# A causal mask moved from TensorE matmuls to VectorE additions in PSUM

### What is the reference?

```python
scores = jnp.einsum('bhqd,bhkd->bhqk', qh, kh) / np.sqrt(HD).astype(np.float32)
causal = jnp.tril(jnp.ones((s, s), bool))
scores = jnp.where(causal, scores, -jnp.inf)
attn = jax.nn.softmax(scores, axis=-1)
out = jnp.einsum('bhqk,bhkd->bhqd', attn, vh)
```

### What does the change do?

The mask matmuls are dropped, and with them their repeated halves of identity and mask and the copies that made them. One bf16 mask of 128 x 128 is kept. In front of the maxima VectorE adds it in PSUM to the diagonal block of each row block, for both heads at once: four additions per pair, and a wait for them before the maxima. The load of the expert biases, which later take the mask's place in SBUF, waits for the last addition.

```diff
@@ scores, on TensorE
-                if blk == 3:
-                    free(at)
-                    products(masked=False)
-                    masks(3, 3 * P, 1, first=False)
-                    free((n, 2))
-                    masks(2, 2 * P, 1, first=True)
-                elif blk == 2:
-                    products(masked=True)
-                else:
-                    free(at)
-                    products(masked=False)
-                    masks(1, P, 2, first=False)
+                if at in before_in_slot:
+                    w.wait_ge(s_exp, (*before_in_slot[at], 1))
+                first_row, last_row = ROWS_OF[blk][0], ROWS_OF[blk][-1]
+                for i in ROWS_OF[blk]:
+                    col, width = SCORE_COL[i], (i + 1) * P
+                    n_cols = max(width, MIN_COLS)
+                    for term, (qq, kk) in enumerate(split3(q[n % 2], k[n % 2])):
                         for odd in range(2):
+                            mine, last = slice(HD * odd, HD * odd + HD), i == last_row and term == 2
+                            m = pe.matmul(bank_pair[:, odd, col:col + n_cols], qq[mine, i * P:(i + 1) * P], kk[mine, 0:n_cols],
+                                          start=(term == 0 and i == first_row), stop=last, skip_group_check=True)
+                            if last:
+                                m.then_inc(s_pe.of((n, blk, odd)), 1)
@@ soften, on VectorE
                 w.wait_ge(s_exp, (n - 2, 1, 1), n >= 2)
-                w.wait_ge(s_pe, (n, blk, 1))
+                for odd in range(2):
+                    w.wait_ge(s_pe, (n, blk, odd))
+                own_block = causal.rearrange("p (i c) -> p i c", i=1).broadcast_to([P, 2, P])
+                for i in ROWS_OF[blk]:
+                    part = SB[slot[at]][:, :, SCORE_COL[i] + i * P:SCORE_COL[i] + (i + 1) * P]
+                    m = dve.tensor_tensor(part, part, own_block, op=ALU.add)
+                m.then_inc(s_masked.of(at), 1)
+                w.wait_ge(s_masked, at)
                 for i in ROWS_OF[blk]:
                     m = dve.tensor_reduce(nmax[n % 2][:, i, :], SB[slot[at]][:, :, SCORE_COL[i]:SCORE_COL[i] + (i + 1) * P],
                                           AX.X, ALU.max, negate=True)
@@ load_b1, on SyncE
+                w.wait_ge(s_masked, (B * PAIRS - 1, 1))
                 sp.dma_start(kept.b1T, d['b1T']).then_inc(b1_in.of(0), 16)
```

More of the change, by code:

```diff
@@ L126, in __init__ @@
         self.bits = sb("bits", [P, 6, P], BF16)
-        self.ident_of, self.mask_of, self.tri, self.onesb = (self.bits[:, at, :] for at in (slice(0, 2), slice(2, 4), 4, 5))
+        self.mask, self.tri, self.onesb = (self.bits[:, at, :] for at in (3, 4, 5))
         self.ebase = sb("ebase", [P, E])
@@ L434, in first_attention @@
         ones, half = sb("ones", [P, 2]), sb("half", [P, N_TILES])
-        identb, maskb = sb("identb", [P, P], BF16), sb("maskb", [P, P], BF16)
         b2, b2_hi = sb("b2", [P, D]), sb("b2_hi", [P, D], F32R)
@@ L488, in first_attention @@
         b2_zero, b2_in = signal("b2_zero", [0]), landed("b2_in", range(len(GATE_AT)))
-        b2_ready, halves_set = signal("b2_ready", ["cast", "hi", "lo"]), signal("halves_set", [0])
-        mask_set, bq_scaled, bo_added = signal("mask_set", ["fill", "identb", "maskb"]), signal("bq_scaled", [0]), signal("bo_added", [0])
+        b2_ready = signal("b2_ready", ["cast", "hi", "lo"])
+        mask_set, bq_scaled, bo_added = signal("mask_set", ["fill", "set"]), signal("bq_scaled", [0]), signal("bo_added", [0])
         x_of = lambda b: x_in[b % X_BUFS] if b < B else ahead.x1_0
@@ L859, in get_b2_ready, with scale_bq @@
                 dve.tensor_tensor(ahead.b2s[lo_rows, :], b2[lo_rows], f32(b2_hi[lo_rows]), op=sub).then_inc(b2_ready.of("lo"), 1)
[L861 to L868, removed]
+            def scale_bq():
                 w.wait_ge(small_in, "rb")
@@ L918, in vector @@
                 if b == 2:
-                    repeat_halves()
+                    scale_bq()
                 if done >= 0:
@@ L983, in gpsimd @@
             pool.memset(b2[:], 0.0).then_inc(b2_zero.of(0), 1)
-            for tile, fill in ((identb, 0.0), (maskb, 0.0), (ahead.tri, 1.0), (ahead.onesb, 1.0)):
-                i = pool.memset(tile[:], fill)
+            for tile, fill in ((ahead.mask, 0.0), (ahead.tri, 1.0), (ahead.onesb, 1.0)):
+                i = pool.memset(tile, fill)
             i.then_inc(mask_set.of("fill"), 1)
             w.wait_ge(mask_set, "fill")
[L988 to L991, removed]
+            pool.affine_select(out=ahead.mask, in_=ahead.mask, compare_op=ALU.is_ge, fill=NEG, base=0,
+                               pattern=[[-1, P]], channel_multiplier=1).then_inc(mask_set.of("set"), 1)
             pool.affine_select(out=ahead.tri[:], in_=ahead.tri[:], compare_op=ALU.is_ge, fill=0.0, base=-1,
@@ L1165, in cross_attention @@
         bqT, bkT, bvT, bo, rw, rb = ahead.bqT, ahead.bkT, ahead.bvT, ahead.bo, ahead.rw, ahead.rb
-        ident_of, mask_of, tri, onesb = ahead.ident_of, ahead.mask_of, ahead.tri, ahead.onesb
+        causal, tri, onesb = ahead.mask, ahead.tri, ahead.onesb
         ebase, probs, sentinel, number = ahead.ebase, ahead.probs, ahead.sentinel, ahead.number
@@ L1236, in cross_attention @@
         s_max, s_inv, s_norm = (signal(n, of_scores) for n in ("s_max", "s_inv", "s_norm"))
+        s_masked = signal("s_masked", of_scores)
         t_pe, t_ev = signal("t_pe", turns), signal("t_ev", turns)
@@ L1381, in tensor @@
                 bank_pair = SB[slot[at]]
[L1383 to L1397, removed]
@@ L1399, in masks @@
-                def masks(to, first_col, blocks_, first):
-                    for half in range(2):
-                        for odd in range(2):
[L1402 to L1408, removed]
```

### What does the profiler show before the change?

The page is one execution under the profiler, slowest core; times in us unless marked ns, Lnnn a source line. Parts: engine busy times, 40 slices in busy tenths (PEclk is TensorE's granted clock), DMA queues, the critical chain, the costliest instruction groups (busy, mean ns, idle before and its releaser), DMA issues.

```text
span 1540.0 us, 34263 instructions
## 1 busy us (share of the span) xinstructions
PE 1487.2 (97%) x11627; PEld 1244.0 (81%) x11627; DVE 1125.0 (73%) x2738; ACT 1060.1 (69%) x2712; POOL 481.5 (31%) x403
## 2 busy tenths in 40 slices
PE   5999999999999999999999999997999999999997
PEld 4989777777777777777777776775999999999997
DVE  6888776678677677777777777777989666766664
ACT  5777576676676677667667667666876767777675
POOL 3344100001302202203203203104467754546476
PEclk9999999999999999999999999999999999999999
DMA  4231690280770860850921202026778877777785
GB/s 112 82 97 56 206 249 2 62 229 16 224 212 23 240 189 27 257 167 34 273 72 50 95 2 70 31 98 211 174 168 214 206 187 178 173 189 176 192 195 81
DMA packets 163354, 212.40 MB, mean 138 GB/s; under 512 B 16576, under 2 KB 125424, under 8 KB 163184
## 3 DMA queue, kind: packets, MB, share of 16 engines
q1 hardware_dynamic: 136176, 173.56, 38.2%
q0 software_dynamic: 26736, 36.65, 12.4%
q10 hardware_dynamic: 272, 0.00, 0.0%
HBM read 88.27 MB, written 121.90 MB: 136 GB/s over the span
## 4 chain that ended last, share of the span: by engine, by line
PE 74%; ACT 13%; DVE 9%; issue 3%; DMA 0%; POOL 0%; DVEq 0%; ACTq 0%; POOLq 0%
PE ex_Y L2023 12%; PE ex_H L2003 11%; PE xa_work L1361 7%; PE xa_S L1394 6%; PE xa_work L1442 6%; PE xa_work L1459 6%; PE xa_work L1430 6%; ACT xa_prob L1541 6%; PE xa_work L1372 5%; ACT xa_probT L1555 3%; PE a_work L579 3%; DVE xa_nmax L1669 2%; PE ex_X L1979 2%; DVE xa_prob L1681 2%; PE a_work L657 2%
## 5 line engine op out<-in xcount | busy, mean ns | idle before, releaser
L1541 ACT ACTIVATE xa_prob<-xa_S,xa_nmax 128x512 f32<-128x512 f32 (+3 forms) x512 | 266.4, 536 | 110.9 <-DVE xa_nmax L1669 110.0
L2023 PE MATMUL ex_Y<-experts_w_hi,ex_hT 128*128 x1144 | 215.8, 280 | 1.2 <-DVE ex_hT L2114 1.1
L2003 PE MATMUL ex_H<-ex_xT,ex_w 128*128 128x256 f32 x1536 | 199.3, 286 | 0.7 <-DVE ex_xT L2110 0.4
L1669 DVE TENSOR_REDUCE xa_nmax<-xa_S 128x2 f32<-128x1024 f32 (+3 forms) x256 | 197.8, 814 | 1.9 <-PE xa_S L1405 1.9
L1555 ACT ACTIVATE xa_probT<-xa_work 128x512 f32<-128x512 f32 x256 | 139.7, 603 | 82.8 <-PE xa_work L1430 73.3
L1855 POOL DMA_INDIRECT expert_rows<-kept_xn,kept_rows x112 | 112.6, 1005 | 260.1 <-DVE xa_prob L1681 217.9
L2003 PEld LDWEIGHTS ex_H<-ex_xT,ex_w 128*128 128x128 f32 x1536 | 187.7, 191 | 1.2 <-issue 1.2
L2023 PEld LDWEIGHTS ex_Y<-experts_w_hi,ex_hT 128*128 128x128 f32 x1144 | 180.3, 188 | 2.8 <-issue 2.0
L2143 POOL DMA_INDIRECT out<-ex_y,ahead_bits x83 | 147.1, 1773 | 98.8 <-POOLq L2139 28.6
L1681 DVE TENSOR_SCALAR xa_prob<-xa_prob,xa_sums 128x512 f32<-128x512 f32 (+3 forms) x512 | 169.0, 383 | 6.8
L1430 PE MATMUL xa_work<-ahead_ident,xa_prob 128*128 128x128 f32 x1280 | 155.4, 276 | 8.3 <-DVE xa_prob L1681 7.2
(11 more groups left out here) (428 smaller groups left out, 3664.5 us busy)
## 6 DMA issues: line engine op xcount, KB each, us to landing
expert_rows<-xa_room_of_w_hi_and SPq DMA_DIRECT2D x256, 273.0 KB
ahead_ctx<-in_w SPq DMA_DIRECT2D x31, 512.0 KB
ahead_x<-in_w SPq DMA_DIRECT2D x30, 512.0 KB
kept_x<-expert_rows SPq DMA_DIRECT2D x44, 273.0 KB
ex_w_raw<-in_w SPq DMA_DIRECT2D x18, 512.0 KB
experts_w_lo<-in_w SPq DMA_DIRECT2D x6, 1024.0 KB, 5.4
kept_xn<-expert_rows SPq DMA_DIRECT2D x20, 273.0 KB
expert_rows<-xa_room_of_w_hi_and SPq DMA_DIRECT2D x38, 136.5 KB, 7.5
```

The lines of the kernel that those rows point to most:

```text
L1541: m = act.activation(prob[n % 2][:, odd, PROB_AT[i]:PROB_AT[i] + width], SB[slot[at]][:, odd, col:col + width], ACT.Exp, bias=nmax[n % 2][ ...
L1669: m = dve.tensor_reduce(nmax[n % 2][:, i, :], SB[slot[at]][:, :, SCORE_COL[i]:SCORE_COL[i] + (i + 1) * P], AX.X, ALU.max, negate=True)
L2003: m = pe.matmul(bank[:, (f % 2) * ROWS:(f % 2 + 1) * ROWS], ww[:, c, f * P:(f + 1) * P], xx[:, c, :], start=(i == 0), stop=(i == len(terms ...
L2023: m = pe.matmul(YB[a][:, 0:D], hh[:, f, a * P:(a + 1) * P], W2[:, bass.ds(own * WE + f * D, D)], start=(i == 0), stop=(i == len(terms) - 1))
```

### How fast was the old version?

| what | before |
|---|---|
| median of the timed runs | 1545.63 us |
| the profiled execution | 1541.77 us, span 1540.0 us |
| TensorE matmuls busy | 1487.2 us (97%) |
| VectorE busy | 1125.0 us (73%) |
| ScalarE busy | 1060.1 us (69%) |
| second attention, 300 to 500 us: TensorE, VectorE, ScalarE busy | 198.57, 150.19, 137.97 of 200 us |
| chain that ended last | PE 74%, ACT 13%, DVE 9% |

### Faster or slower?

Change in run time: +3.0%.

The kernel after the change takes 1590.97 us, the median of four runs (1590.36 to 1594.56), against 1545.08 us before in the same comparison: 45.9 us more, a ratio of 1.0297 (95% interval 1.0273 to 1.0321). The profiled execution took 1594.56 us with a span of 1592.8 us. It is the slowest of the four, and the profiled execution before took 1541.77 us, so the two traces lie 52.8 us apart, more than the medians do.

What follows compares the result with a forecast made beforehand. TensorE only just sets the pace, with a second path through VectorE and ScalarE close behind. About 4.5 us net loss per batch, eight batches some 36 us, less overlooked slack 32 us: 1577 us, range 1545 to 1605.

Steps and rivals of the forecast that it cites:

- The main cause: Second attention: two additions per pair (0.8 us) stand in front of the last maxima, straight on the second path.
- TensorE is the bound for most pairs, but only just: Second attention, 600 to 712 us: the chain of waits runs through TensorE for most pairs; mask matmuls there take 0.36 us per pair.
- the path through VectorE and ScalarE: Second path: maxima (1.02 us), exponentials (1.73 us), division, then turns; pairs with no output projection have no slack on it.
- One addition takes 0.41 us, four per pair 105 us: VectorE's addition of 128x256: about 0.41 us, four per pair 1.65 us, 105 us in all.
- What the mask matmuls give back: Dropped mask matmuls on TensorE: two pairs with output projections per batch of eight gain 0.36 us each.
- What the additions cost, a net 4.5 us a batch: Per batch: three or four pairs lose 1 to 1.5 us, the rest of six 0.3 to 0.8; about 4.5 us net.
- slack that might have been overlooked: Allowance on the sum over eight batches: some 36 us of loss was lowered to 32 us.
- The first additions delay the exponentials of row block 3 and the copies behind them: Additions before the long rows delay first exponentials by some 0.5 us, and queued copies on ScalarE whose banks TensorE awaits.
- The way to the other side: VectorE's idle time absorbs the additions, TensorE stays the bound, 23 us come back: 1523 us; faster by over 0.2% had 0.14.

### Why was the prediction right, and which of its terms were off?

**The forecast was slower, 1577 us within 1545 to 1605; measured were 1590.97 us against 1545.08 us.** The main cause is the one that it named. VectorE's additions stand in front of the maxima, on a loop from VectorE to ScalarE, back to VectorE and on to TensorE that had next to no slack, so they lengthen most pairs of heads. The same additions, placed behind the maxima instead, took the kernel to 1540.12 us, and no masking at all to 1531.32 us. So of the 59.7 us that the additions cost, 50.9 us (85%) come from their place and 8.8 us from the work itself. In the traces, cut from one pair's last division to the next pair's, three stretches of a batch of eight pairs that hold no output projection and do not follow one grew by 1.26 or 1.27 us with the additions in front of the maxima, and by nothing (within 0.01 us) with the same work behind them. The experiment with the work elsewhere did its additions on SBUF data that nobody waits for, so a small part of the 50.9 us could be due to the data read from PSUM; that each takes 418 ns there and 422 ns here leaves little room for it. It also has no wait of the maxima for the additions, which belongs to the place in front of them; that wait is worth an estimated 0.12 us each time (last section), 0.24 of the 1.26 us, and no run leaves it out.

**TensorE is the bound for most pairs, but only just: right for about half of them.** Between 500 and 700 us it was busy for 198.79 of 200 us before and for 185.15 us after, although the change only took work away from it. But without masks and additions only four of the eight stretches of a batch (each from one pair's last division to the next pair's) got shorter; the others already hung on the path through VectorE and ScalarE. The waits of TensorE's weight loads, before, 300 to 900 us (us in total, times, longest):

```profile
PEld xa_work L1372 <- ACT xa_probT L1555: 9.8, 27, 0.5
PEld xa_work L1430 <- DVE xa_prob L1681: 8.8, 22, 0.7
...
PEld xa_S L1394 <- ACT xa_prob L1541: 1.8, 5, 0.4
```

After:

```profile
PEld xa_work L1395 <- DVE xa_prob L1653: 23.8, 30, 0.9
PEld xa_S L1383 <- ACT xa_prob L1506: 22.2, 30, 1.4
PEld xa_work L1364 <- ACT xa_probT L1520: 21.9, 25, 1.2
```

The first and the third of these after were forecast: turns that wait for the division, and projections that wait for the copies of turned probabilities. The second, scores that wait until the exponentials have freed their pair of banks, was not in the sum. TensorE's matmuls themselves stand still for less: in the same view they wait 14.2 us for the division, 10.9 us for the copies and 10.0 us for score banks. Whether the wait for score banks adds to the loss, or only takes the place of a wait at the turns that come later, no run shows.

**One addition takes 0.41 us, four per pair 105 us: right.** They take 422 ns each, 256 of them 108 us (102.2 us of busy time, as two in a row overlap a little). The Trainium skill, "VectorE: DVE Perf Modes", section on the TRN2 errata, gives an fp32 tensor_tensor of N elements as (N+151)/0.96 ns; worked out for 256 that is an estimate of 424 ns, and both traces agree (422 ns in PSUM, 418 ns in SBUF).

**What the mask matmuls give back, 0.36 us in each of the two pairs of a batch with output projections, about 6 us in all: too small.** Without masks and additions the kernel took 15.0 us less, where two pairs in eight give 8 x 2 x 0.36 = 5.8 us. The traces show why: in a middle batch three stretches got 0.39 to 0.44 us shorter and a fourth 0.25 us, and four kept their length within 0.04 us, 1.6 us in all. So about twice as many pairs wait for TensorE as this sum had counted, and most of them gain a little more.

**What the additions cost, a net 4.5 us a batch: too small, and by more.** It allowed 1 to 1.5 us in three or four pairs and 0.3 to 0.8 us in the rest of six. In the batch read from the two traces, cut at the last division of each of its eight pairs, four stretches lost 1.26 or 1.27 us, one 0.90 and one 0.46, and the two behind the output projections, which were to gain, came out at +0.06 and -0.23 us. The sum is 6.24 us instead of 4.5. So the full loss of a pair without slack was sized right; too small were the losses of the rest, above all of the two pairs that were to gain. The forecast's own terms, taken at the middles of their ranges, make 4.7 to 5.4 us a batch, so its 4.5 was low by its own account. On top of it 4 us were taken off for slack that might have been overlooked; the runs show none, and the first batch lost 9.67 us.

**Luck had a part in how near the number came.** The additions cost 59.7 us, where the forecast's terms allow 38 us before the gain is taken off (8 x (4.5 + 0.72) less 4), and the mask matmuls gave back 15.0 us instead of 5.8. The two errors, 22 and 9 us, work against each other, and some 13 us of them are left.

**The first additions delay the exponentials of row block 3 and the copies behind them: right, but it is the smaller half.** With the additions of row blocks 3 and 2 alone the kernel took 14.6 us more than before, with those of row blocks 1 and 0 alone 25.7 us more. A bound on VectorE's total work would have made the two alike. The traces agree: the stretches without slack grew by 0.45 to 0.47 and by 0.78 or 0.79 us.

**The way to the other side, VectorE's idle quarter takes the additions up and all 23 us come back: it fails on both counts.** The idle time is there, but behind the maxima, while VectorE waits for ScalarE; additions put into it did cost only 8.8 us. And even with no additions at all only 15.0 of the 23 us came back, as only about half of the pairs wait for TensorE.

**The clock is not the cause.** The granted clock was 1.00 between 300 and 1080 us in both kernels, though between 300 and 900 us TensorE now stands still for 11 to 14 us more in every 200; and the batches there lost 5.9 to 6.2 us each. In the second attention after the change it fell only before and behind that stretch: to 0.63 from 180 to 184 us and to 0.57 from 280 to 284 us, each time after 4 us in which TensorE was busy for 1.72 and 2.38 us, and to 0.70 to 0.96 between 1090 and 1120 us. From 182 to 184 us it was 0.50, the lower of its two levels. How much of the first batch's 9.67 us is due to that, no run parts.

### What carries over to other kernels?

Before work is moved from a full engine to one that is idle for a quarter of the time, look where that idle time lies. Here it lay behind the maxima, in the wait for the exponentials, and work put in front of them lengthened a loop of three engines: about 108 us of additions cost 60 us there and 9 us behind. The Trainium skill, "Perfetto Trace Analysis", "Identifying the Most-Contended Engine", says to optimize the engine with the highest occupancy first, and to judge TensorE by its MFU (its arithmetic as a share of the peak) or by the busy share of its weight loads. By the latter it was TensorE here (81% of the span before, VectorE 73%). This case shows that relief for TensorE is lost when it is paid for on the path that TensorE waits for next.

### What did the runs show of the hardware?

The additions' place in memory made next to no difference: 422 ns in place in PSUM, 418 ns from SBUF with a bf16 result. Two that follow each other without a wait take 0.75 us together rather than 0.84, so about 0.09 us of each overlaps the one before. The wait of the maxima for the additions, on the same engine, is short but not free: the maxima start 0.04 us after the two additions end (706.35 to 706.39) and 0.03 us after the single one (711.42 to 711.45). In the kernel before, where they need not wait for the instruction ahead of them, they start 0.08 us before it ends (673.43 against 673.51). So each wait is worth an estimated 0.12 us, 23 us for the three of a pair in 64 pairs if all of it stood on the path. The reduction behind it is 10 ns longer (1224 ns instead of 1214 for 128x1024).
